# The mixture's second layer as four 64x64 tiles, with its norm scale folded into the weights and half of its rectifiers fused with the gate

## The diff under test

Halves h = 0 and 1 of a pair of experts are one step of the second layer. It has four products of 64x64, one for each pair of a row half and a column half of the array; for h = 1 the experts stand in swapped order in the first layer, so that the four tiles differ. The norm's scale is multiplied into W2 on chip (a transposed wide copy of the scale, four products on VectorE). Where a unit is rectified on VectorE, relu(z + s) is taken as max(z, -s) + s; the rest, s times Wo, is added to the bias bo by a product with `owner`, a 0/1 input. In chunk 0 half of the units are rectified on ScalarE and half on VectorE, and then gated; in chunk 1 VectorE does maximum and gate in one instruction from PSUM. The split of the involution's weights into three parts moves from VectorE to GpSimd, and the order of gates, third layers and ln 2 changes. Four steps of the program have new places: `SPREAD_STEP, LOGIT_STEP, EXP_STEP, GATE_STEPS = 0, 1, 1, [2, 3]`, counted in pairs. The diff, cut to its core:

```diff
+            pool.memset(bo_full[:, :, :], 0.0).then_inc(pool_done, 1)
...
-            bias_parts(bo_parts, F("bo"), POOL_GSEL)
+            for t in range(NT):
+                pool.wait_ge(bo_ready, 3)
+                bias_parts(bo_parts[:, t], bo_full[:, t], POOL_GSEL + 5 * t)
...
+            w2 = V("w2")
             pool.wait_ge(pool_done, POOL_B2)
+            pool.wait_ge(tok_hi_ready, NHALF * NT)
+            pool.tensor_copy(tparts[:, 0], w2).then_inc(pool_done, 1)
+            pool.wait_ge(pool_done, POOL_B2 + 1)
...
-                if u >= 3:
-                    act.wait_ge(z2_done, u - 2)
-                act.activation(h1[:, u % 3, :], ps[:, FFN_Z1[u % 2], :], ACT.Relu, bias=bn_shift[:, p:p + 1],
-                               scale=bn_scale_in[:, p:p + 1]).then_inc(h1_ready, 1)
-
-            def relu2(u):
-                t, p, h = UNITS[u]
-                act.wait_ge(z2_done, u + 1)
-                if u >= UT:
-                    act.wait_ge(h2w_ready, u - UT + 1)
-                act.activation(h2[:, u % UT, :], ps[:, FFN_Z2[u % 2], :], ACT.Relu,
-                               bias=bn_shift[:, NP + p:NP + p + 1],
-                               scale=bn_scale[:, NP + p:NP + p + 1]).then_inc(h2_ready, 1)
+                if u >= 4:
+                    act.wait_ge(z2_done, u // NHALF - 1)
+                column = NP * h + p
+                act.activation(h1[:, u % 4, :], ps[:, FFN_Z1[u % 2], :], ACT.Relu,
+                               bias=bn_shift[:, column:column + 1],
+                               scale=bn_scale_in[:, column:column + 1]).then_inc(h1_ready, 1)
+
+            def relu2(v):
+                t, p, h = UNITS[NHALF * v]
+                act.wait_ge(z2_done, v + 1)
+                act.activation(h2[:, NHALF * v, :], ps[:, FFN_Z2[0], :], ACT.Relu,
+                               bias=bn_shift[:, 2 * NP + p:2 * NP + p + 1]).then_inc(h2_act_ready, 1)
 
             token_high(0, 0)
             relu1(0)
             relu1(1)
-            for u in range(NU):
-                if u + 2 < NU:
-                    relu1(u + 2)
-                relu2(u)
+            for u in range(NPAIR):
+                if u + 1 < NPAIR:
+                    relu1(2 * u + 2)
+                    relu1(2 * u + 3)
+                if u < NPAIR // NT:
+                    relu2(u)
...
+            dve.tensor_copy(scale_wide[:, :, :], bn_scale[:, 2 * NP:3 * NP].unsqueeze(2).to_broadcast([128, NP, 128])
+                            ).then_inc(scale_ready, 1)
             step(dve.tensor_tensor(bn_tmp[:, :], bn[:, 0], bn[:, 3], ALU.subtract))
             step(dve.tensor_tensor(bn_var[:, :], bn_tmp[:, :], bn_scale[:, :], ALU.mult))
             dve.tensor_tensor(bn_shift[:, :], bn_var[:, :], bn[:, 2], ALU.add).then_inc(bn_ready, 1)
+            dve.wait_ge(bn_ready, 1)
+            signal(dve.tensor_scalar(bn_floor[:, :], bn_shift[:, 2 * NP:3 * NP], -1.0, None, ALU.mult))
+            dve.wait_ge(in_ffn, 16)
+            dve.tensor_tensor(shift_owner[:, :, :], F("owner").rearrange("p (a e) -> p a e", a=NP),
+                              bn_shift[:, 2 * NP:3 * NP].unsqueeze(2).to_broadcast([128, NP, 3 * NE]),
+                              ALU.mult).then_inc(owner_ready, 1)
 
             ln_rsqrt(0, [0])
+            scale_rows = ps[:, SCALE_BANK, :].rearrange("q (p m) -> q p m", p=NP)
+            w2 = F("w2").rearrange("q (s p o) -> q s p o", s=2, p=NP)
+            dve.wait_ge(scale_done, 1)
+            for swapped in range(2):
+                for h in range(NHALF):
+                    parity = h ^ swapped
+                    dve.tensor_tensor(w2_scaled[half(h), swapped], w2[half(h), swapped],
+                                      scale_rows[half(h), :, C * parity:C * (parity + 1)], ALU.mult
+                                      ).then_inc(w2_ready, 1)
             ln_apply(0, 0)
+            dve.wait_ge(owner_done, 1)
+            dve.wait_ge(pool_done, POOL_BOROWS)
+            bo = F("bo")[0:3 * NE, :]
+            correction = ps[0:3 * NE, OWNER_BANK, 0:C]
+            dve.tensor_copy(bo_full[0:3 * NE, 0, 0:C], bo).then_inc(bo_ready, 1)
+            dve.tensor_tensor(bo_full[0:3 * NE, 0, C:2 * C], bo, correction, ALU.add).then_inc(bo_ready, 1)
+            dve.tensor_tensor(bo_full[0:3 * NE, 1, :].rearrange("k (h c) -> k h c", h=2),
+                              bo.unsqueeze(1).to_broadcast([3 * NE, 2, C]),
+                              correction.unsqueeze(1).to_broadcast([3 * NE, 2, C]), ALU.add).then_inc(bo_ready, 1)
...
+            dve.wait_ge(w1_ready, 1)
+            straight = w1_parts[:, 0].rearrange("q s (p e c) -> q (s p) e c", p=NP, e=2)
+            turned = w1_swapped[:, :, :, :, :].rearrange("q s p e c -> q (s p) e c")
+            for e in range(2):
+                dve.tensor_copy(turned[:, :, e], straight[:, :, 1 - e]).then_inc(swapped_ready, 1)
...
+            def relu2(v):
+                t, p, h = UNITS[NHALF * v]
+                dve.wait_ge(z2_done, v + 1)
+                dve.tensor_scalar(h2[:, NHALF * v + 1, :], ps[:, FFN_Z2[1], :], bn_floor[:, p:p + 1], None,
+                                  ALU.max).then_inc(h2_dve_ready, 1)
+
+            def relu2_gated(u):
+                t, p, h = UNITS[u]
+                dve.wait_ge(z2_done, u // NHALF + 1)
+                if PLACE[u] >= RING:
+                    dve.wait_ge(f3_done, PLACE[u] - RING + 1)
+                dve.scalar_tensor_tensor(h2w[:, PLACE[u] % RING, :].rearrange("p (i n) -> p i n", i=2),
+                                         ps[:, FFN_Z2[h], :].rearrange("p (i n) -> p i n", i=2),
+                                         bn_floor[:, p:p + 1],
+                                         gate_b[:, p].unsqueeze(1).to_broadcast([128, 2, PIX]),
+                                         ALU.max, ALU.mult).then_inc(h2w_ready, 1)
+
+            def gated(u):
+                t, p, h = UNITS[u]
+                if h == 0:
+                    dve.wait_ge(h2_act_ready, p + 1)
+                else:
+                    dve.wait_ge(h2_dve_ready, p + 1)
+                dve.wait_ge(gate_bready, p // 2 + 1)
+                if PLACE[u] >= RING:
+                    dve.wait_ge(f3_done, PLACE[u] - RING + 1)
+                dve.tensor_tensor(h2w[:, PLACE[u] % RING, :].rearrange("p (i n) -> p i n", i=2),
+                                  h2[:, u % UT, :].rearrange("p (i n) -> p i n", i=2),
+                                  gate_b[:, p].unsqueeze(1).to_broadcast([128, 2, PIX]),
+                                  ALU.mult).then_inc(h2w_ready, 1)
+
+            def y1_sum(t):
+                dve.wait_ge(f3_done, T0_DONE if t == 0 else NU)
+                dve.tensor_tensor(chunk(y1, t), ps[:, FFN_Y[t], :], chunk(x1, t), ALU.add).then_inc(y1_ready, 1)
+
+            relu2(0)
...
+            relu2(1)
...
             token_low(0, 1)
-
...
+            relu2(2)
+            relu2(3)
+            for u in GATED[0:14]:
+                if u < UT:
+                    gated(u)
+                else:
+                    relu2_gated(u)
+            y1_sum(0)
             weight_parts(1, M("w1"))
-            for u in range(6):
-                gated(u)
...
-            for u in range(6, 10):
-                gated(u)
-            y1_sum(0)
-            for u in range(10, 12):
-                gated(u)
-            for u in range(12, 14):
-                gated(u)
+            for u in GATED[14:]:
+                relu2_gated(u)
             ln_rsqrt(2, [0])
...
-            keep_clock(7, 6)
+            keep_clock(SCALE_BANK, 2)
+            pe.wait_ge(in_early, 16)
+            pe.wait_ge(scale_ready, 1)
+            for p in range(NP):
+                last = pe.transpose(ps[:, SCALE_BANK, 128 * p:128 * (p + 1)], scale_wide[:, p], E("ident"))
+            last.then_inc(scale_done, 1)
+            pe.wait_ge(in_ffn, 16)
+            pe.wait_ge(owner_ready, 1)
+            for p in range(NP):
+                last = pe.matmul(ps[0:3 * NE, OWNER_BANK, 0:C], shift_owner[:, p], F("wo")[:, C * p:C * (p + 1)],
+                                 start=(p == 0), stop=(p == NP - 1))
+            last.then_inc(owner_done, 1)
             ln_spread(0, 0)
-            pe.wait_ge(in_early, 16)
 
 
             def qkv(t, bq, bk, bv):
                 pe.wait_ge(ln_out, t + 1)
+                if t == 0:
+                    pe.wait_ge(w2_ready, 4)
+                    pe.wait_ge(bo_ready, 3)
...
+                if l == 0 and h == 1:
+                    pe.wait_ge(swapped_ready, 2)
                 for part in range(2):
-                    last = pe.matmul(ps[:, bank, :], w1_parts[:, l, part, 128 * p:128 * (p + 1)],
-                                     chunk(tok_parts[:, h], t), start=(part == 0), stop=(part == 1))
+                    if l == 0 and h == 1:
+                        w1 = w1_swapped[:, part, p].rearrange("q e c -> q (e c)")
...
-            def ffn2(u):
-                t, p, h = UNITS[u]
```

(125 more changed lines are left out.)

56 lines of the change are left out of this document (10 added, 46 removed).

## The computation

```python
    def _L0_ffn_ref(x, Wr, br, W1, b1, g1, be1, m1, v1, W2, b2, g2, be2, m2, v2, Wo, bo):
        BN_EPS = 0.001
        def _bn(h, g, b, m, v):
            return g * (h - m) * jax.lax.rsqrt(v + BN_EPS) + b
        feat = jnp.mean(x, axis=0)
        w = jax.nn.softmax(feat @ Wr + br, axis=-1)
        h = jnp.einsum('bfd,edh->bfeh', x, W1) + b1
        h = jax.nn.relu(_bn(h, g1, be1, m1, v1))
        h = jnp.einsum('bfeh,ehk->bfek', h, W2) + b2
        h = jax.nn.relu(_bn(h, g2, be2, m2, v2))
        y = jnp.einsum('bfeh,ehd->bfed', h, Wo) + bo
        return jnp.einsum('bfed,fe->bfd', y, w)
...
    x = x + _L0_conv_ref(_ln_c(x), L0_conv_Wq, L0_conv_bq, L0_conv_Wk, L0_conv_bk, L0_conv_Wv, L0_conv_bv, L0_conv_Wp, L0_conv_bp)
    t = _to_tokens(x)
    t = t + _L0_ffn_ref(_ln_t(t), L0_ffn_Wr, L0_ffn_br, L0_ffn_W1, L0_ffn_b1, L0_ffn_g1, L0_ffn_be1, L0_ffn_m1, L0_ffn_v1, L0_ffn_W2, L0_ffn_b2, L0_ffn_g2, L0_ffn_be2, L0_ffn_m2, L0_ffn_v2, L0_ffn_Wo, L0_ffn_bo)
```

## Baseline

| what | before |
|---|---|
| time, median of 2 runs | 159.96 us (158.67 to 161.24) |
| profiled execution, its own time | 157.36 us |
| its span | 155.3 us |
| TensorE busy (PE) | 135.4 us, 87% |
| VectorE busy (DVE) | 100.9 us, 65% |
| ScalarE busy (ACT) | 79.5 us, 51% |
| GpSimd busy (POOL) | 31.0 us, 20% |
| chain that ended last | PE 71%, DVE 17%, ACT 4% |
| second layer (L1113), 16 units | 16.4 us of PE |
| third layer (L1127), 16 units | 8.1 us of PE |
| second rectifier (L462) x16 on ACT | 12.3 us, 770 ns each |
| gate product (L725) x16 on DVE | 10.8 us, 717 ns each |

### Profiler output for the unedited kernel

The page is one execution under the profiler, slowest core; times in us unless marked ns, Lnnn a source line. Parts: engine busy times, 40 slices in busy tenths (PEclk is TensorE's granted clock), DMA queues, the critical chain, the costliest instruction groups (busy, mean ns, idle before and its releaser), DMA issues.

```text
span 155.3 us, 2683 instructions
## 1 busy us (share of the span) xinstructions
PE 135.4 (87%) x964; PEld 72.3 (47%) x964; DVE 100.9 (65%) x317; ACT 79.5 (51%) x149; POOL 31.0 (20%) x46
## 2 busy tenths in 40 slices
PE   4973979999979999999997979999597699999991
PEld 1452547676635545333532756577464451432220
DVE  1587385778677369993566346486468969776661
ACT  3140437967626979955821615676022368923400
POOL 5698860000000060059300000000000340000000
PEclk9998799999999999999999999999999957999998
DMA  5970000000000000000000000000000000000101
GB/s 160 402 318 4 0 0 2 4 0 0 2 0 0 0 4 0 0 0 0 0 6 0 0 0 0 0 4 0 8 4 0 0 0 2 0 0 6 68 0 68
DMA packets 1309, 4.13 MB, mean 27 GB/s; under 512 B 144, under 2 KB 272, under 8 KB 1296
## 3 DMA queue, kind: packets, MB, share of 16 engines
q1 hardware_dynamic: 1008, 3.54, 5.9%
q10 hardware_dynamic: 288, 0.42, 0.8%
HBM read 3.43 MB, written 0.52 MB: 25 GB/s over the span
## 4 chain that ended last, share of the span: by engine, by line
PE 71%; DVE 17%; ACT 4%; issue 4%; DMA 2%; DVEq 0%
PE ps L1098 9%; PE ps L1113 8%; PE ps L1306 6%; PE ps L969 6%; PE ps L1127 5%; PE ps L974 4%; PE ps L1025 3%; PE ps L1268 3%; PE ps L982 3%; PE ps L1299 3%; PE ps L1251 3%; DMA early_sb<-in_early 2%; PE ps L991 2%; PE ps L1008 2%; PE ps L1053 2%
## 5 line engine op out<-in xcount | busy, mean ns | idle before, releaser
L1098 PE MATMUL ps<-a_sb,w_parts 128*128 128x512 f16 x64 | 21.0, 419 | 1.0 <-ACT a_sb L533 0.5
L533 ACT ACTIVATE a_sb<-ps,moe_sb,z_scale 128x512 f32<-128x512 f32 x16 | 12.3, 776 | 10.6 <-PE ps L1098 10.3
L1113 PE MATMUL ps<-h,ffn_sb 128*128 128x512 f32 x32 | 16.4, 599 | 0.0
L379 ACT ACTIVATE sq<-ps 128x512 f32<-128x512 f32 x8 | 4.8, 597 | 20.8 <-PE ps L969 20.8
L454 ACT ACTIVATE h<-ps,bn_shift,bn_scale_in 128x512 f32<-128x512 f32 x16 | 12.2, 768 | 4.2 <-PE ps L1098 4.1
L462 ACT ACTIVATE h<-ps,bn_shift,bn_scale 128x512 f32<-128x512 f32 x16 | 12.3, 770 | 3.7 <-PE ps L1113 3.2
L933 DVE TENSOR_TENSOR windows<-a_sb,ps 128x512 f32<-128x512 f32 x16 | 10.2, 683 | 4.2 <-PE ps L1299 1.6
L725 DVE TENSOR_TENSOR windows<-h,gate_b 128x512 f32<-128x512 f32 x16 | 10.8, 717 | 3.2 <-ACT h L462 3.0
L369 POOL TENSOR_TENSOR k_sb<-x_sb,tn 128x512 f32<-128x512 f32 x2 | 3.0, 1518 | 48.1 <-DVE tn L612 48.1
L1098 PEld LDWEIGHTS ps<-a_sb,w_parts 128*128 128x128 f16 x64 | 5.6, 106 | 14.4 <-issue 6.3
L991 PE MATMUL ps<-idle 128*128 128x512 bf16 x40 | 11.1, 411 | 1.2 <-DVE idle L554 1.2
(11 more groups left out here) (212 smaller groups left out, 257.5 us busy)
## 6 DMA issues: line engine op xcount, KB each, us to landing
moe_sb<-in_moe SPq DMA_DIRECT2D x1, 974.0 KB, 10.0
ffn_sb<-in_ffn SPq DMA_DIRECT2D x1, 968.0 KB, 7.2
x_sb<-in_x SPq DMA_DIRECT2D x2, 256.0 KB, 3.5
out<-centred SPq DMA_DIRECT2D x2, 256.0 KB, 2.0
conv_sb<-in_conv SPq DMA_DIRECT2D x1, 490.0 KB, 7.9
early_sb<-in_early ACTq DMA_DIRECT2D x1, 278.0 KB, 4.2
early_sb<-in_early ACTq DMA_DIRECT2D x1, 129.0 KB, 3.3
```

The lines of the kernel that those rows point to most:

```text
L533: act.activation(hg[:, u % HG, :], ps[:, MOE_Z[u % 2], :], ACT.Gelu, bias=M("b1")[:, p:p + 1], scale=z1_scale[:, 1:2]).then_inc(hg_ready, 1)
L1098: last = pe.matmul(ps[:, bank, :], w1_parts[:, l, part, 128 * p:128 * (p + 1)], chunk(tok_parts[:, h], t), start=(part == 0), stop=(part = ...
L1113: pe.matmul(ps[:, FFN_Z2[u % 2], :], F("w2")[:, 128 * p:128 * (p + 1)], h1[:, u % 3, :], start=True, stop=True).then_inc(z2_done, 1)
```

## On the chip

The kernel now needs 5.4% more time.

The changed kernel took 166.81 us (median of 11 runs, 165.00 to 168.12), the kernel before beside it 158.85 us (median of 10, 156.43 to 161.56). The ratio is 1.054, with a 95% interval of 1.046 to 1.062: slower by 5%. Executions of one kernel spread by 2 to 3% here, so positions inside the traces are used beside the times.

A forecast was written before the change was run, and what follows sets the result against it. The prediction took the mixture stage to be bound by TensorE. It summed 4.3 us (start) + 0.3 (swap) - 2.0 (mixture) to about 2.5 us slower, giving 162.3 us, between 157 and 166.

The forecast's parts named there:

- The start: Ahead of the first projections: VectorE's new preparation, partly held by GpSimd's memset, was to cost about 4.3 us more.
- The copy of the scale: At the start on VectorE: the scale_wide copy was to be held by GpSimd's memset to about 11.2 us.
- The swap of the first weights: At the start: swapping the first weights was to add 0.3 us.
- The tiles: Mixture's second layer: four 64x64 products at once make a pair cost what one unit cost, saving 6.9 us of TensorE time.
- the mixture, predicted 2.0 us shorter up to the second sum: Mixture, from the stage's start to y1_sum(1): VectorE's waits take part of the tiles' gain; the sum comes about 2 us earlier.
- The walk through the new order: Mixture: new instruction order followed with the old kernel's durations, including bank waits and y1_sum(1) behind the norm; about 2 us earlier.
- The strongest other way: Whole kernel: VectorE's waits hide under first- and third-layer products, most of 6.9 us comes through, start costs 3; 156.5 us, no separate chance.

## Looking back

### Why the prediction was wrong

The prediction gave 162.3 us with a range of 157 to 166, about 2.5 us slower than before. Measured were 166.81 us against 158.85, a ratio of 1.054. The direction was right and the size was not.

**The main cause.** The new preparation stands on VectorE ahead of the first projections and beside GpSimd's memsets, and delays all behind it: the norm scale folded into W2, the floors for the maximum, and the corrected bias. The mixture starts at 54.4 us instead of 48.5. With that work left out it started at 48.7, and the kernel took 162.1 us (ratio 1.029, 1.009 to 1.049). The second cause is the order at the mixture's end: the second chunk's sum stands behind the first chunk's norm on VectorE. With that sum taken early as well the kernel took 158.9 us, ratio 1.002 (0.995 to 1.009), and nothing of the loss was left.

In the traces the changed kernel is 8.7 us longer, where the prediction's terms add up to 2.6. Of the 6.1 us between, 1.3 lie in the start, 4.1 in the mixture up to its second sum, and 0.7 behind it.

**The start, predicted 4.3 us up to the projections: right in the total.** They begin at 19.02 instead of 14.66, 4.4 us later. The copy of the scale was expected to be held by GpSimd's memset to about 11.2; it ended at 11.55, after 3.84 us. The Trainium skill states in "GPSIMD Engine Reference", section "1. Specifications", that GpSimd's interfaces to the on-chip memory are shared with VectorE, in contention with VectorE instructions that use two ports for one input or have two inputs there. The trace agrees on the first kind; on the second it depends on GpSimd's operation (see the last section). The floors had no price of their own in the prediction; the next memset held them for 1.25 us. That the total is right to 0.1 us is in part luck. When the table was cleared earlier the copy fell to 2.08 us, under the next memset, and the mixture started 1.7 us earlier.

**What came behind the projections: left out.** Another 1.5 us were lost before the mixture. A step of the second norm, 0.85 us in the chain before, took 1.58, because GpSimd's product for row_sel, held up by the corrected bias, now ran beside it (23.28 to 25.18); a later one took 0.90 in place of 0.18. That is 1.25 us. The other 0.3 are the projections' four instructions, 3.76 us instead of 3.46. The granted clock was 0.50 from 12 to 24 us, where it had been 0.78 to 1.00; but in the kernel with only the sum taken early they took the same 3.76 us with a recorded clock of 1.00, so the recorded clock doesn't explain them alone. The swap of the first weights, predicted at 0.3 us, cost nothing that shows: in the kernel without the start's work, which keeps the swap, the mixture starts at 48.7.

**The tiles: right in kind, a little too cheap.** One pair's second layer was predicted to cost what one unit cost, 0.86 us; it took 1.02 to 1.09. Over eight pairs that is 1.3 to 1.8 us (an estimate) of the 6.9 us that they were to save. With two whole products in its place a pair took 1.72 us, and the last third layer ended 4.2 us later, counted from the mixture's start. The Trainium skill, "TensorEngine Tiling (Array Packing)", section "Available Configurations", has four tiles of 64x64; by section "PSUM Bottleneck" of the same page, emptying PSUM may become the bound after a fourfold speedup of TensorE. Here the layer became not twice as fast, and the trace shows it in the first pairs even so: the chain goes through VectorE's maxima of the second layer (59.57 and 63.24, 0.67 us each).

**The step that failed: the mixture, predicted 2.0 us shorter up to the second sum, measured 2.1 us longer** (38.4 us against 36.3). Counted from the mixture's start, the last third layer ended 1.2 us earlier than in the kernel before (34.4 against 35.6), so part of the tiles' gain came through; from there to the second sum's end it took 4.0 us instead of 0.7. The walk through the new order had named the waits, on the second layer's banks and of the sum behind the norm, but it came out too short. Two parts of the stage were tested:

- The gate steps and the low token parts were taken at their old durations. GpSimd had been given the split of the involution's weights, and ran it beside them. In the kernel with the start's work left out and the sum early, the split was held back until the gates were spread. The cast of the gate fell from 0.53 to 0.17 us and the low parts from 1.80 to 1.40, and the third layers began 1.1 us earlier, counted from the mixture's start. The time fell from 158.9 to 156.1 us, but by the traces only about 1 us of that is the wait's own: the rest lies ahead of the mixture, which the edit doesn't touch, and behind its second sum, under another granted clock.
- The sum behind the norm was in the walk, and taking it early gave 3.2 us back.

With both, and the start's work left out, the second sum ended 34.2 us after the mixture's start, 2.1 us ahead of the kernel before. So the 2.0 us were there, but with another order than the one they were predicted for. As the walk counted the late sum, that order isn't what it missed. The other 3 us or so of its 4.1 us, beyond the 1.1 of the first point, can't be put to single waits: the prediction gives only its end, and they weren't tested piece by piece.

**A term that was missing: the clock behind the mixture.** From 88.8 to 92.9 us TensorE had nothing but four transposes. Its granted clock, 1.00 up to 88 us, was 0.50 from 92 to 100 us, the next product took 2.05 us where such a product had taken 1.11, and the way from the second sum to the last norm grew from 6.9 to 9.6 us. The program's order in this stretch is that of the kernel before. The kernels that keep it bear the clock out: with the second layer as whole products the clock was 0.79 there and the way took 8.2 us; with the start's work left out, and with the table cleared early, it fell to 0.50 and the way took 10.2 and 10.6. Against that, 1.9 us came back later, in the involution, where the kernel before has a stall of 1.73 us (last section).

The strongest other way in the prediction was 156.5 us, with most of the tiles' 6.9 us coming through and the start costing only 3. No run shows it. The kernel with the start's work left out, the sum early and the split late took 156.1 us, but its start costs nothing and its mixture is shorter by 2.1 us, not by most of 6.9; that the two times are near each other says nothing for that way.

### What to carry to other kernels

A faster product on TensorE is worth what the engines that empty PSUM and the preparation leave of it: here 4.2 us, against a start that is 5.9 us later for preparing weights whose first product comes 38 us behind the first projection (57.17 against 19.02). Count a small copy at a kernel's start together with what the neighbour engine does at that moment; and when work is moved to an engine that "has time", look at which steps of the other engine it will stand beside. If a sum that the next stage begins with stands behind a norm, take it first: the idle time costs once, and the clock that falls in it costs again.

### What was not expected of the hardware

A memset of GpSimd held VectorE's one-input copies and tensor_scalar from SBUF (3.84 us for a copy where one of the same size took 0.43 elsewhere, 1.25 us for 128x4 elements), while steps with two SBUF inputs of 128x12 ran in 0.17 us beside the memset of 6.12 to 7.38 (the norm steps from 6.31 on). Beside a GpSimd product of two inputs such a step took 1.58 us. So in these traces what GpSimd runs decides which VectorE instructions it holds.

In the kernel before TensorE's issue stalls for 1.73 us in the middle of the involution's small products, with nothing to wait for in the profile. The chain of waits of the kernel before:

```profile
107.48 2.21 PE ps L1268 x130
109.69 1.73 issue
111.43 1.09 PE ps L1268 x62
```

The kernel with the second layer as whole products has a like one (1.47 us before 123.68); the others, whose programs have the 64x64 tiles, have none in that place, and what is left of their spans after the last norm is 1.6 to 1.9 us shorter than in the kernel before. The chain doesn't show what it waits for; it wasn't tested.
